# Perceiver block, heads stage: one output bank for both heads, normalisation and rounding of the values moved to GpSimd

## The diff under test

Both heads' outputs share the columns of one bank as 128 rows: head 1 is computed first with the weights of both heads (128 rows), and head 0 then overwrites its own 64 rows; one copy and one subtraction of 128 x 256 take them out. GpSimd normalises all four tiles. GpSimd also makes the high part of the values, in two halves.

```diff
@@ -809,7 +809,7 @@
         pT = m.psum("pT", [P, 2, IT, N])
-        pO = [m.psum(f"pO{i}", [P, 2, N]) for i in range(2)]
+        pO = [m.psum(f"pO{i}", [P, 512]) for i in range(2)]
         pP = [m.psum(f"pP{i}", [P, 512]) for i in range(2)]
...
@@ -820,14 +820,12 @@
         names = ("projected", "qkh_ok", "qkl_ok", "vh_ok", "vl_ok", "scored", "biased", "exp_ok",
-                 "recip_ok", "norm_ok", "norm2_ok", "turned", "pth_ok", "ptl_ok", "multiplied", "oh_ok", "ol_ok")
+                 "recip_ok", "norm_ok", "turned", "pth_ok", "ptl_ok", "multiplied", "oh_ok", "ol_ok")
         s = {n: m.sem(n) for n in names}
...
-        POOLS_SHARE = {False: 3, True: 2}
...
@@ -893,7 +891,6 @@
                         wait_at(pe, s["norm_ok"], i, UB, u + 1)
-                        wait_at(pe, s["norm2_ok"], i, UB, u + 1)
                         wait_at(pe, s["ptl_ok"], i, UB, u)
...
@@ -909,10 +906,12 @@
                         wait_at(pe, s["ol_ok"], i, UB, u + 1)
-                        for h in range(2):
+                        for h in (1, 0):
                             for jt in range(IT):
-                                mm = three_passes(pe, pO[u % 2][0:DH, h, :],
-                                                  [a[:, b * IT + jt, h * DH:(h + 1) * DH] for a in v[par]],
+                                mm = three_passes(pe, pO[u % 2][0:(h + 1) * DH, 0:N],
+                                                  [a[:, b * IT + jt, 0:(h + 1) * DH] for a in v[par]],
                                                   [a[:, h, jt, :] for a in pt[u % 2]], jt == 0, jt == IT - 1)
...
@@ -929,12 +928,6 @@
-                def high_of_v(i, pair):
-                    wait_at(act, s["multiplied"], i, UB, max(B * (pair - 1), min(pair, 1)))
-                    act.activation(v[pair % 2][0][:, :, :], g.v[:, :, bass.ds(i * (2 * P) + pair * P, P)],
-                                   ACT.Copy).then_inc(s["vh_ok"], 1)
...
@@ -967,15 +960,10 @@
                         wait_at(act, s["multiplied"], i, UB, u + 1)
-                        for h in range(2):
-                            ins = act.activation(g.oT[0][h * DH:(h + 1) * DH, i * 2 + pair, b * N:(b + 1) * N],
-                                                 pO[u % 2][0:DH, h, :], ACT.Copy)
-                        ins.then_inc(s["oh_ok"], 1)
-                    if k % B == 3 and not (last and k // B + 1 >= 2):
-                        high_of_v(i, k // B + 1)
+                        act.activation(g.oT[0][:, i * 2 + pair, b * N:(b + 1) * N], pO[u % 2][:, 0:N],
+                                       ACT.Copy).then_inc(s["oh_ok"], 1)
                 for piece in range(B):
                     high_of_qk(0, 0, piece)
-                high_of_v(0, 0)
                 passes(slot)(act)
...
@@ -986,9 +974,15 @@
-                def low_of_v(i, pair, half):
-                    wait_at(pool, s["vh_ok"], i, 2, pair + 1)
+                def parts_of_v(i, pair, half):
+                    wait_at(pool, s["multiplied"], i, UB, max(B * (pair - 1), min(pair, 1)))
+                    carry(pool, g.pool_passed)
                     par, tiles = pair % 2, slice(half * TT // 2, (half + 1) * TT // 2)
+                    pool.tensor_copy(v[par][0][:, tiles, :], g.v[:, tiles, bass.ds(i * (2 * P) + pair * P, P)]
+                                     ).then_inc(s["vh_ok"], 1)
+                    wait_at(pool, s["vh_ok"], i, 4, pair * 2 + half + 1)
+                    carry(pool, g.pool_passed)
                     pool.tensor_tensor(v[par][1][:, tiles, :], g.v[:, tiles, bass.ds(i * (2 * P) + pair * P, P)],
...
@@ -997,16 +991,16 @@
                         carry(pool, g.pool_passed)
-                        for a in range(POOLS_SHARE[last]):
+                        for a in range(2 * IT):
                             ins = pool.tensor_scalar(prob[u % 2][:, a, :], prob[u % 2][:, a, :],
...
                     if k >= B and k % B < 2 and not (last and k // B >= 2):
-                        low_of_v(i, k // B, k % B)
+                        parts_of_v(i, k // B, k % B)
                 for half in range(2):
-                    low_of_v(0, 0, half)
+                    parts_of_v(0, 0, half)
                 passes(slot)(pool)
...
@@ -1038,12 +1032,6 @@
                         dve.reciprocal(recip[:, u % 2, :], sums[:, u % 2, :]).then_inc(s["recip_ok"], 1)
-                        wait_at(dve, s["recip_ok"], i, UB, u + 1)
-                        carry(dve, g.dve_passed)
-                        for a in range(POOLS_SHARE[last], 2 * IT):
-                            ins = dve.tensor_scalar(prob[u % 2][:, a, :], prob[u % 2][:, a, :],
-                                                    recip[:, u % 2, a:a + 1], 1.0, ALU.mult, ALU.mult)
-                        ins.then_inc(s["norm2_ok"], 1)
                     if k >= 2 and not (last and k - 2 >= UB):
...
@@ -1053,10 +1041,8 @@
                         wait_at(dve, s["oh_ok"], i, UB, u + 1)
-                        for h in range(2):
-                            o = [a[h * DH:(h + 1) * DH, i * 2 + pair, b * N:(b + 1) * N] for a in g.oT]
-                            ins = dve.tensor_tensor(o[1], pO[u % 2][0:DH, h, :], o[0].bitcast(F32), ALU.subtract)
-                        ins.then_inc(s["ol_ok"], 1)
+                        o = [a[:, i * 2 + pair, b * N:(b + 1) * N] for a in g.oT]
+                        dve.tensor_tensor(o[1], pO[u % 2][:, 0:N], o[0].bitcast(F32), ALU.subtract).then_inc(s["ol_ok"], 1)
                 for piece in range(B):
...
```

## What the kernel has to compute

```python
q = (x @ Wq).reshape(b, n, h, d).transpose(0, 2, 1, 3)        # b 4, n 256, h 16, d 64
k, v = jnp.split(x @ Wkv, 2, axis=-1)                          # then laid out like q
dots = jnp.einsum('bhid,bhjd->bhij', q, k) * scale + _rel_bias(rel_emb, n)[None]
attn = jax.nn.softmax(dots, axis=-1)
out = jnp.einsum('bhij,bhjd->bhid', attn, v)
return out.transpose(0, 2, 1, 3).reshape(b, n, h * d) @ Wo + bo
```

## Baseline

| | |
|---|---|
| time, median of 3 runs | 741.62 us (741.48 to 741.73) |
| profiled execution, span from first to last instruction | 737.9 us |
| TensorE busy, matmuls | 612.5 us, 83% |
| VectorE (DVE) busy | 468.6 us, 63% |
| ScalarE (ACT) busy | 388.4 us, 53% |
| GpSimd (POOL) busy | 358.5 us, 49% |
| busy in 460 to 480 us, within the heads stage: PE, DVE, ACT, POOL | 19.78, 18.83, 18.91, 10.66 us of 20 |

### One profiled run, no edit

One profiled execution on the slowest core, in us unless ns is written; L12 is line 12 of the kernel. 1 busy time (PEld: TensorE's weight loads), 2 busy tenths in 40 slices (PEclk: granted clock), 3 DMA queues, 4 the chain that ended last, 5 costly groups with the idle time before them and its releaser, 6 DMA issues. The chain is left out here.

```text
span 737.9 us, 12360 instructions
## 1 busy us (share of the span) xinstructions
PE 612.5 (83%) x4078; PEld 535.0 (73%) x4078; DVE 468.6 (63%) x1101; ACT 388.4 (53%) x752; POOL 358.5 (49%) x280
## 2 busy tenths in 40 slices
PE   3799988988998856749899999996697699899970
PEld 1598967876897756738678888875694598799960
DVE  5746485577558436752489999998458588433333
ACT  3466644654663513222489999987314406166620
POOL 2677655674775323322244455533175274235545
PEclk9899999999999985969999999999898999999995
DMA  8253432241537870002111111201334012436435
GB/s 295 71 214 120 202 135 114 114 155 72 223 118 179 100 109 21 1 8 85 58 37 37 36 36 36 78 1 58 121 146 171 1 58 92 149 97 227 157 112 149
DMA packets 28870, 77.34 MB, mean 105 GB/s; under 512 B 3776, under 2 KB 15744, under 8 KB 23968
## 3 DMA queue, kind: packets, MB, share of 16 engines
q1 hardware_dynamic: 27296, 72.66, 30.9%
q0 software_dynamic: 1536, 4.20, 2.1%
HBM read 60.92 MB, written 15.93 MB: 104 GB/s over the span
## 5 line engine op out<-in xcount | busy, mean ns | idle before, releaser
L352 POOL TENSOR_TENSOR cross_cNl<-sets_rawN,cross_cNh 128x1024 fp32r<-128x1024 f32 x32 | 77.2, 2414 | 48.0 <-ACT cross_cNh L303 47.6
L427 DVE TENSOR_TENSOR cross_ptl<-cross_pT,cross_pth 128x512 fp32r<-128x512 f32 x64 | 44.1, 690 | 85.8 <-ACT cross_pth L317 85.6
L345 POOL TENSOR_TENSOR sets_cTl<-sets_rawT,sets_cTh 128x1024 fp32r<-128x1024 f32 x30 | 72.8, 2427 | 48.1 <-ACT sets_cTh L296 47.7
L77 PE MATMUL cross_pO<-cross_cNh,cross_pth 128*128 128x256 f32 x256 | 79.1, 309 | 11.4 <-DVE cross_ptl L427 11.4
L1001 POOL TENSOR_SCALAR all_lent<-all_lent,heads_recip 128x256 f32<-128x256 f32 x90 | 46.2, 527 | 79.9 <-DVE heads_recip L1040 79.9
L330 ACT ACTIVATE cross_prob<-cross_pS,cross_negmax 128x1024 f32<-128x1024 f32 x32 | 35.7, 1115 | 85.0 <-DVE cross_negmax L442 83.3
L79 PE MATMUL cross_pO<-cross_cNh,cross_ptl 128*128 128x256 f32 x256 | 73.6, 288 | 0.0
L78 PE MATMUL cross_pO<-cross_cNl,cross_pth 128*128 128x256 f32 x256 | 73.6, 287 | 0.0
L954 ACT ACTIVATE all_lent<-all_lent,heads_negmax 128x256 f32<-128x256 f32 x128 | 63.2, 498 | 0.1
L77 PEld LDWEIGHTS cross_pO<-cross_cNh,cross_pth 128*128 128x128 f32 x256 | 49.6, 194 | 14.7 <-DVE cross_ptl L427 13.1
L77 PE MATMUL cross_pS<-sets_cTh,cross_qh 128*128 128x512 f32 x128 | 53.4, 417 | 5.8 <-DVE cross_ql L383 5.8
(11 more groups left out here) (300 smaller groups left out, 1998.9 us busy)
## 6 DMA issues: line engine op xcount, KB each, us to landing
sets_rawT<-ctxT SPq DMA_DIRECT2D x16, 1024.0 KB, 6.6
sets_rawN<-ctxN SPq DMA_DIRECT2D x16, 1024.0 KB, 4.9
bias_table<-cr_table SPq DMA_DIRECT2D x1, 4096.0 KB, 47.0
at_room<-fc SPq DMA_DIRECT2D x8, 512.0 KB, 4.0
exp_down_raw<-fc SPq DMA_DIRECT2D x8, 512.0 KB, 5.1
heads_bias<-bias_table SPq DMA_DIRECT2D x8, 384.0 KB, 3.3
places<-out_zeros SPq DMA_DIRECT2D x8, 320.0 KB, 8.3
all_x<-Wqk SPq DMA_DIRECT2D x8, 256.0 KB, 3.2
```

The lines of the kernel that those rows point to most:

```text
L77: pe.matmul(out, lhs[0], rhs[0], start=start, stop=False)
L345: pool.tensor_tensor(cT[i][1][:, :, cols], rawT[i][:, :, cols], cT[i][0][:, :, cols].bitcast(F32), ALU.subtract).then_inc(s["cTl_ok"], 1)
L352: pool.tensor_tensor(cN[i][1][:, rows, :], rawN[i][:, rows, :], cN[i][0][:, rows, :].bitcast(F32), ALU.subtract).then_inc(s["cNl_ok"], 1)
L427: dve.tensor_tensor(pt[u % 2][1][:, :, :], pT[u % 2][:, :, :], pt[u % 2][0][:, :, :].bitcast(F32), ALU.subtract).then_inc(s["ptl_ok"], 1)
```

## A guess before measuring

The prediction took a dependency ring, level with TensorE's work, to bound the heads stage: 0.46 us more per slot, 12.4 us over 27 slots, counted as 11, with small changes in last slots and drain; 753.0 us, range 746.0 to 757.5.

## Timing with the edit

New time over old: 1.0041, so close to no change.

The changed kernel takes 744.88 us (741.4 to 747.77, 20 runs); the kernel before, measured again beside it, 741.67 us (739.99 to 744.09, 20 runs). The ratio is 1.0041 with a 95% interval of 1.0028 to 1.0054: slower by about 3 us.

The account below looks back on a forecast made before the run.

Parts of the forecast that it names:

- this ring: Heads stage loop: transposes, bias operation, reciprocal, GpSimd's normalisation, next transposes; turn of 4.69 us, level with TensorE's work, would become 5.21.
- the fourth tile: GpSimd's normalisation in the heads stage: one more tile inside the ring, 0.52 us by 1.55/3.
- slack against the engines: Loop slots: 0.06 us of the longer turn taken as slack against equally full engines, so 5.15 us, 0.46 more.
- 27 slots of 0.46: Loop slots with projections, about 27 of the 32 units: growth of 12.4 us in all.
- a deduction of only 1.4 us: Loop: some slots already exceed 4.69 us through extra roundings, so 11 us counted instead of 12.4.
- The last slots: Slots without projections: period 5.06 us set by VectorE, then 5.15 by the ring; change under 0.5 us in all.
- the drain: End of the heads stage: later normalisation costs about 1 us, merged copy and subtraction give back 0.8.
- The relief of VectorE and ScalarE: Heads stage loop: work taken off both, about 0.41 us for one of VectorE's subtractions, does not shorten the ring.
- the matrix products keep their count and the columns streamed: TensorE in the changed kernel: matrix products keep count and columns streamed; no added time was given.

## Afterwards

### Why the prediction was wrong: the right mechanism, its size taken nearly four times too large

**The main cause.** GpSimd's fourth tile of normalisation lengthens a ring that turns once per slot: transposes of a unit free its probabilities' buffer, the bias operation of the unit two later overwrites that buffer, the reciprocal of the unit between follows on VectorE, GpSimd normalises that unit, TensorE transposes it. The forecast named this ring, and it is what the runs showed, but it forecast 11 us more (753.0) and the kernel took 3.2 us more (744.88 against 741.67). Of the loop's slots, one for each of the 32 units that the stage handles, the plain ones (four of eight) were 4.69 us before, set by TensorE's own work with the ring just under it, and 4.93 after, set by the ring (0.38 + 1.85 + 0.05 + 1.27 + 1.38). The move of the normalisation made by itself in the kernel before cost 5.0 us (ratio 1.0067, 1.0045 to 1.0090; 4.1 us by the medians) and gave the same 4.93 us. Taken back in the changed kernel, it left a kernel 2.2 us faster than the one before (0.9971, 0.9957 to 0.9985). And with a third buffer of probabilities, all engines' work unchanged, the changed kernel took 735.09 us, about 10 less.

**The step that failed: the fourth tile was put at 0.52 us.** That was a third of the 1.55 us that three tiles took before. The forecast took away 1.55 from the ring and put in 2.07, where the trace after has 1.84 to 1.85, 0.46 a tile. The three tiles were not alike: in the slot that was read, the one that ran beside VectorE's tile took 0.64 us, the two others 0.93 together. Giving VectorE's tile to GpSimd also took that hindrance away. The changed kernel with only three tiles normalised and none on VectorE shows it by itself: 1.39 to 1.40 us for three where it was 1.49 or 1.55, and no tile above 487 ns where the kernel before has some of 644. So the normalisation grew by 0.29 us and the plain slot by 0.24, not by 0.46. The 0.06 us that the forecast deducted as slack against the engines was right: the ring went from 4.63 to 4.93, the slot from TensorE's 4.69 to 4.93. By itself this step takes the forecast for the loop from 12.4 us (27 slots of 0.46) to 6.5. The Trainium skill, page "SBUF — State Buffer", section "Who interferes with whom", says that a VectorE tensor_scalar in a two-port mode and a GpSimd operation exclude each other from a shared port pair, the loser blocked fully. The direction agrees; the size is less, for GpSimd's tile was prolonged by about 0.16 us (in other slots by 0.09) while VectorE's record lasts 0.35, of which 0.29 lie after GpSimd's start. No run here shows whether VectorE's operation ran in such a mode, or which part of its record holds a port.

**The second step that failed: the growth was applied to all 27 slots of the loop with a deduction of only 1.4 us.** In one turn of the loop, which is eight slots, four slots of eight were at 4.69 to 4.70 us and grew by 0.23 to 0.24. One was at 5.17 and stayed, one went from 4.89 to 4.93, two grew by 0.22 and 0.14. In the 5.17 us slot before, the transposes started 0.47 us after GpSimd's end. They waited for VectorE's subtraction, that for ScalarE's copy of the transposed scores, and that copy stood behind ScalarE's rounding of new weights (0.62 us) and waited 0.22 us more, which the profile puts down to TensorE's products with the values; the ring had slack there to take in a longer normalisation. Summed, the eight slots grew by 1.34 us, 0.17 each, and the loop's 26 by 4.79 us (of which 0.67 in the first two) where the forecast had 11. The period was read from a slot of 4.69 us; the mean was 124.93 / 26, or 4.81.

**The last slots and the drain.** The forecast had a change below 0.5 us, and a drain 0.2 longer. The last slots went from 5.06 to 4.93 us, for they too are now set by the ring with its four tiles of 1.84 us, and with the interval behind them 1.3 us were gained. The drain lost 0.8, where the forecast had put 1 us for the later normalisation against 0.8 for the merged copy and subtraction; which of the two was wrong is open.

**The relief of VectorE and ScalarE.** The forecast held that it would not shorten the loop. That is right to a small amount: with the normalisation shared as before, one output bank and the values' rounding on GpSimd, 26 slots took 123.98 us in place of 124.93, and the kernel 2.2 us less. The gain lies in slots that had been longer, such as 4.89 to 4.64 us; the plain ones went from 4.69 to 4.72. The rows give the reason: TensorE's products with the values take 1.49 us in place of 1.46 when half of them have 128 weight columns. The forecast held that the matrix products keep their count and the columns streamed, which is so, but it gave the wider weights no price; that is 0.03 us a slot. With a tile left unnormalised as well, a turn of eight slots takes 38.03 us against 38.50 before, so even without the ring only 0.06 us a slot, 1.5 us in the loop, was to be had there. VectorE's busy time of 93.07 us in 100 was close to full without being what set the plain slots.

**What stays open.** The shared bank and the rounding of values were undone together, never one by one. Why one slot in eight takes about 5.2 us in all six kernels (5.15 to 5.29, with three buffers too) was read from waits alone and was not tried.

### What to carry to other kernels

Look for the ring before giving work to the idle engine: an engine busy half of the time can still stand in the chain through which a buffer comes free, and of the 0.29 us by which the work moved there grew, 0.24 came out in every plain slot, while work taken from nearly full engines beside the ring gave only 2.2 us in 742. For the size, take the period's mean over a whole turn of the loop and not one slot, and price an added tile from the tiles that ran undisturbed, looking at minimum and maximum of the rows and not their mean. A third buffer for the probabilities that close the ring was worth about 10 us here, three times what the change cost.

### What was not expected of the hardware

A 128 x 256 tile scaled on GpSimd takes 0.48 us alone (0.46 from one to the next) and up to 0.64 when a 0.35 us normalisation on VectorE, SBUF to SBUF, runs beside it. VectorE's subtraction from PSUM (1.2 us) ran beside GpSimd's normalisation in the changed kernel too, and there four tiles took 1.84 to 1.85 us in every slot. With 128 weight columns in place of 64 in half of a unit's twelve products with the values, these took 1.48 to 1.49 us from start to start in place of 1.46; this is read from rows, and no run changed the weights' width alone.
